# Gate and node scores moved into the attention tails, rows stored from the normalised tiles, and the first tree placed first

## The diff under test

- `gate_rows` is gone from the three stages, with the copies on ScalarE and the sums of halves on VectorE. `gate_scores` makes the scores alone, two matmuls a tile that accumulate, in the last units of the attention stages (5 tiles before the transposes of batch 6, 9 before those of batch 7, the last 2 behind them; in the third attention by blocks of 4 tiles), and VectorE moves them out of PSUM at the end of the attention stage.
- In the first two attentions each batch's rows are stored to DRAM from the normalised tile xs, one DMA a batch; the next normalisation waits for it. The last batch is normalised on VectorE. In the second attention those stores stand between the loads of the context.
- The third attention's normalised rows are written straight into the tiles that the tree stage scatters from.
- The placing of rows in the tree stage is done for the first tree alone, then for the other two; the scatters of the first tree wait for the first part only.
- The three bfloat16 parts of the leaf biases are made on 96 partitions instead of 6 and brought into their place through DRAM.

```diff
-T_CHOSEN, T_PLACED, T_STEPS = 10, 33, 36
+T_CHOSEN, T_FIRST, T_PLACED, T_STEPS = 10, 33, 52, 55
...
-        strip = [sb(f"strip{i}", [P, P + 2 * g]) for i, g in enumerate(NGATE_OF)]
+        gate_w = [sb(f"gate_w{i}", [P, KD, g]) for i, g in enumerate(NGATE_OF)]
...
-        def gate_rows(pe, i, g_in, r_full):
+        def gate_scores(pe, i, bank, first, tiles):
 
             g = NGATE_OF[i]
-            for t in range(NT):
-                if t >= 8 and t % 4 == 0:
-                    pe.wait_ge(g_in, 2 * (t // 4 - 1))
-                tile = slice(t * P, (t + 1) * P)
-                pe.matmul(ps[:, t % 8, 0:P + g], xnT[:, 0, tile], strip[i][:, g:], start=True, stop=True)
-                pe.matmul(ps[:, t % 8, P + g:2 * (P + g)], xnT[:, 1, tile], strip[i][:, 0:P + g], start=True, stop=True).then_inc(r_full, 1)
-
-        def row_halves(i, t):
-
-            return ps[:, t % 8, 0:2 * (P + 2 * NGATE_OF[i])].rearrange("p (k c) -> p k c", k=KD)[:, :, 0:P]
-
-        def gate_halves(i, q):
-
-            g = NGATE_OF[i]
-            return (ps[:, q % 2 * 4:q % 2 * 4 + 4, P + k * g:P + (k + 1) * g] for k in range(KD))
+            for t in tiles:
+                for k in range(KD):
+                    ins = pe.matmul(ps[:, bank, (t - first) * g:(t - first + 1) * g], xnT[:, k, t * P:(t + 1) * P], gate_w[i][:, k, :],
+                                    start=(k == 0), stop=(k == KD - 1))
+            return ins
 
...
+            score_bank = d_bank("WO", NBATCH - 2)
...
-                    if l == 1:
-
+
+                    def store_rows(b):
+                        sp.wait_ge(xs_in, b + 1)
+                        sp.dma_start(a["xg"][b * SEQ:(b + 1) * SEQ].rearrange("(t p) d -> p t d", p=P), xs[:, :, :]).then_inc(rows_sent, 16)
+
+                    if l == 0:
                         for b in range(NBATCH):
+                            store_rows(b)
+                    else:
+                        for b in range(NBATCH):
+                            if b >= 4:
+                                store_rows(b - 4)
                             wait(sp, v_in, b)
                             sp.dma_start(ts[:, :, :], a["ctx"][b * SEQ:(b + 1) * SEQ].rearrange("(t p) d -> p t d", p=P)).then_inc(ld_v, 16)
+                        for b in range(NBATCH - 4, NBATCH):
+                            store_rows(b)
 
...
-                    def normal(b):
+                    def reciprocal_deviation(b):
 
                         pool.wait_ge(link, 6 * (b + 1))
                         pool.tensor_tensor(sm[:, 7, 0:2], sm[:, 6, 0:2], mhalf[:, 0:2], ALU.pow).then_inc(rstd, 1)
+
+                    def normal(b):
+
                         pool.wait_ge(rstd, b + 1)
                         if b:
                             pool.wait_ge(a_full, a_no["LNT", b - 1] + 1)
+                            pool.wait_ge(rows_sent, 16 * (NBATCH * l + b))
                         for t in range(2):
                             ins = pool.tensor_scalar(xs[:, t, :], x_of(b)(t), sm[:, 4, t:t + 1], sm[:, 7, t:t + 1], ALU.subtract, ALU.mult)
                         ins.then_inc(xs_in, 1)
...
-                            normal(b)
+                            reciprocal_deviation(b)
+                            if b < NBATCH - 1:
+                                normal(b)
...
+                    last = NBATCH - 1
+                    dve.wait_ge(rstd, last + 1)
+                    dve.wait_ge(a_full, a_no["LNT", last - 1] + 1)
+                    dve.wait_ge(rows_sent, 16 * (NBATCH * l + last))
+                    for t in range(2):
+                        ins = dve.tensor_scalar(xs[:, t, :], x_of(last)(t), sm[:, 4, t:t + 1], sm[:, 7, t:t + 1], ALU.subtract, ALU.mult)
+                    ins.then_inc(xs_in, 1)
+                    dve.wait_ge(scored, 1)
+                    scores = ps[:, score_bank, 0:NT * NGATE_OF[l]].rearrange("p (t e) -> p t e", e=NGATE_OF[l])
+                    if l == 0:
+                        dve.tensor_copy(logit[:, :, :], scores).then_inc(score_in, 1)
+                    else:
+                        dve.tensor_tensor(logit[:, :, 0:E1], scores, small[:, 0:E1].unsqueeze(1).broadcast_to([P, NT, E1]), ALU.add).then_inc(score_in, 1)
+                    dve.wait_ge(score_in, 1)
...
+                        if b == NBATCH - 2:
+                            pe.wait_ge(d_free, d_no["WO", b] + 1)
+                            pe.wait_ge(a_free, a_no["LNT", b - 1] + 1)
+                            gate_scores(pe, l, score_bank, 0, range(5))
+                        elif b == NBATCH - 1:
+                            pe.wait_ge(a_free, a_no["LNT", b - 1] + 1)
+                            gate_scores(pe, l, score_bank, 0, range(5, 2 * b))
                         if b is not None:
                             normal_T(b)
+                    pe.wait_ge(a_free, a_no["LNT", NBATCH - 1] + 1)
+                    gate_scores(pe, l, score_bank, 0, range(2 * NBATCH - 2, 2 * NBATCH)).then_inc(scored, 1)
...
-                    for q in range(4):
-                        dve.wait_ge(r_in, 4 * q + 4)
-                        low, high = gate_halves(l, q)
-                        dve.tensor_copy(lg[:, 4 * q:4 * q + 4, :], low).then_inc(gate_in, 1)
-                        dve.wait_ge(gate_in, 2 * q + 1)
-                        dve.tensor_tensor(lg[:, 4 * q:4 * q + 4, :], lg[:, 4 * q:4 * q + 4, :], high, ALU.add).then_inc(gate_in, 1)
-                    if l == 1:
-                        dve.wait_ge(gate_in, 8)
-                        dve.tensor_tensor(lg, lg, small[:, 0:E1].unsqueeze(1).broadcast_to([P, NT, E1]), ALU.add).then_inc(gate_in, 1)
-                    dve.wait_ge(gate_in, 8 + l)
...
-                    for e in (0, 1, 6, 7):
+                    for e in (0, 1, 6, 7, 4, 5):
                         load_second(e)
-                    sp.wait_ge(r_in, NT)
-                    sp.dma_start(a["xg"][0:T].rearrange("(t p) d -> p t d", p=P), x_rows).then_inc(sent, 16)
...
-                    for t in range(NT):
-                        act.wait_ge(r_full, t + 1)
-                        act.activation(x_rows[:, t, :].rearrange("p (k c) -> p k c", k=KD), row_halves(l, t), ACT.Identity).then_inc(r_in, 1)
...
-                    gate_rows(pe, l, gate_in, r_full)
-                    pe.wait_ge(r_in, NT)
-                    pe.wait_ge(gate_in, 8)
...
-                        nrm[blk % 2].result_on_act(act, blk // 2, 0, lambda t: xs4[blk % 2][:, t, :], x_of(blk))
+                        act.wait_ge(pre, 2 * min(blk + 1, NB - 1) + 1)
+                        nrm[blk % 2].result_on_act(act, blk // 2, 0, lambda t: x_row(blk * 4 + t)[:, 0:D], x_of(blk))
...
+                    for blk in range(NB):
+                        dve.wait_ge(scored, blk + 1)
+                        part = 4 * TREES * NODES
+                        own = lambda x: x.rearrange("p (t j) -> p t j", j=TREES * NODES)
+                        dve.tensor_tensor(own(raw[:, blk * part:(blk + 1) * part]), own(ps[:, SCORE_BANK[blk], 0:part]),
+                                          small[:, E1:].unsqueeze(1).broadcast_to([P, 4, TREES * NODES]), ALU.add).then_inc(score_in, 1)
+                    dve.wait_ge(score_in, NB)
...
+                    def node_scores(blk):
+                        pe.wait_ge(xT_in, 2 * blk + 2)
+                        gate_scores(pe, 2, SCORE_BANK[blk], 4 * blk, range(4 * blk, 4 * blk + 4)).then_inc(scored, 1)
...
+                    pe.wait_ge(q_in, 2 * NB)
+                    pe.wait_ge(c_in, 2 * NB)
+                    node_scores(0)
+                    node_scores(1)
                     turn(NB - 2)
+                    node_scores(NB - 2)
                     turn(NB - 1)
+                    node_scores(NB - 1)
...
-            b2x = probT_flat[0:NFLAG, 0:NPAIR * D]
-            b2_mid, b2_low = (prob_flat[0:NFLAG, i * NPAIR * D // 2:(i + 1) * NPAIR * D // 2].bitcast(BF16) for i in range(2))
+            B2W = P
+            B2P = NFLAG * NPAIR * D // B2W
+            b2x = probT_flat[0:B2P, 0:B2W]
+            b2_room_of = [prob_flat[0:B2P, i * B2W // 2:(i + 1) * B2W // 2] for i in range(3)]
+            b2_part = [x.bitcast(BF16) for x in b2_room_of]
...
-                    raw = chB.rearrange("p t l -> p (t l)")[:, 0:LT * NODES]
-                    part_of = NT // 4 * TREES * NODES
-                    nb = small[:, E1:].unsqueeze(1).broadcast_to([P, NT // 4, TREES * NODES])
-                    for q in range(4):
-                        rq = raw[:, q * part_of:(q + 1) * part_of].rearrange("p (t j) -> p t j", j=TREES * NODES)
-                        low, high = gate_halves(2, q)
-                        dve.wait_ge(r_in, 4 * q + 4)
-                        dve.tensor_tensor(rq, low, nb, ALU.add).then_inc(gate_in, 1)
-                        dve.wait_ge(gate_in, 2 * q + 1)
-                        dve.tensor_tensor(rq, rq, high, ALU.add).then_inc(gate_in, 1)
-                    dve.wait_ge(gate_in, 8)
...
```

(137 more changed lines are left out.)

48 lines of the change are left out of this document (4 added, 44 removed).

## The computation

```python
x = x + tanh(g_xattn[0]) * L0_xattn(layernorm(x), ctx)   # 16 heads, causal softmax
x = x + tanh(g_ffn[0])   * L0_ffn(layernorm(x))          # top 2 of 8 experts (x @ Wg), plus a shared one
x = x + tanh(g_xattn[1]) * L1_xattn(ctx, layernorm(x))   # 16 heads, softmax
x = x + tanh(g_ffn[1])   * L1_ffn(layernorm(x))          # argmax of 4 experts (x @ Wg + bg)
x = x + tanh(g_xattn[2]) * L2_xattn(layernorm(x), ctx)   # no softmax, layer norm behind it
x = x + tanh(g_ffn[2])   * L2_ffn(layernorm(x))          # three trees, then attention
x = x + tanh(g_xattn[3]) * L3_xattn(layernorm(x), ctx)   # one head, padded keys
x = x + tanh(g_ffn[3])   * L3_ffn(layernorm(x))          # expert 0 alone
...
def _fff(xf, node_w, node_b, w1, b1, w2, b2):            # each of q, k, v in L2_ffn
    cur = zeros(N)
    for _ in range(4):                                   # 15 nodes, 16 leaves of width 64
        cur = 2 * cur + 1 + (einsum('nd,nd->n', xf, node_w[cur]) + node_b[cur] >= 0)
    sel = one_hot(cur - 15, 16)
    hidden = relu(einsum('nd,ldh->lnh', xf, w1) + b1) * sel.T[:, :, None]
    return einsum('lnh,lho->no', hidden, w2) + sel @ b2
```

## Where the time went without the edit

| what | us |
|---|---|
| time, median of 3 (lowest, highest) | 1544.42 (1541.49, 1549.04) |
| the profiled execution's own time; its span | 1549.25; 1547.5 |
| TensorE, VectorE, ScalarE, GpSimd busy | 1387.5 (90%), 683.4 (44%), 660.2 (43%), 507.0 (33%) |
| mean granted TensorE clock, share of full | 0.948 |
| last normalisation of the second attention, GpSimd, 2 tiles (L634) | 847.46 to 849.88 |
| its transposes on TensorE (L332), idle 6.19 before | 850.03 |
| last out-projection of the first attention (L919), 8 matmuls | 3.63 |
| the same in the second attention | 1.89 |
| tree stage: first instruction of TensorE | 1132.90 |
| its first row scattered; its third tree's last | 1160.82; 1225.45 |

### Its profile

The page is one execution under the profiler, slowest core; times in us unless marked ns, Lnnn a source line. Parts: engine busy times, 40 slices in busy tenths (PEclk is TensorE's granted clock), DMA queues, the critical chain, the costliest instruction groups (busy, mean ns, idle before and its releaser), DMA issues. The chain is left out here.

```text
span 1547.5 us, 28992 instructions
## 1 busy us (share of the span) xinstructions
PE 1387.5 (90%) x9586; PEld 1121.6 (72%) x9587; DVE 683.4 (44%) x2234; ACT 660.2 (43%) x1482; POOL 507.0 (33%) x563
## 2 busy tenths in 40 slices
PE   5999987999999999979997999986677988888798
PEld 3567765789999997647775889984455776666687
DVE  4666733400000003557772510015852655448885
ACT  3255543144444443226664344434243444335452
POOL 4355541022222221033322122215407744322530
PEclk9799998999999999969999999996889999899899
DMA  9600004545665654000000956540034876110000
GB/s 287 168 1 2 2 2 163 177 153 194 212 194 195 210 192 135 28 7 22 15 15 1 290 182 206 198 139 1 1 134 151 273 245 215 51 55 1 1 28 27
DMA packets 114273, 176.92 MB, mean 114 GB/s; under 512 B 20571, under 2 KB 90861, under 8 KB 113529
## 3 DMA queue, kind: packets, MB, share of 16 engines
q1 hardware_dynamic: 103999, 147.40, 30.1%
q0 software_dynamic: 10176, 28.24, 5.1%
HBM read 136.21 MB, written 39.35 MB: 113 GB/s over the span
## 5 line engine op out<-in xcount | busy, mean ns | idle before, releaser
L1442 ACT ACTIVATE kT<-ps,b_sb 128x128 f32<-128x128 f32 x312 | 114.6, 367 | 155.8 <-PE ps L1557 134.7
L718 ACT ACTIVATE wbuf<-ps 128x512 f32<-128x512 f32 (+1 forms) x256 | 123.6, 542 | 84.7 <-PE ps L963 84.2
L1557 PEld LDWEIGHTS ps<-qT,wbuf 128*128 128x128 f32 x1248 | 145.4, 192 | 3.9 <-issue 1.9
L1557 PE MATMUL ps<-qT,wbuf 128*128 128x128 f32 x1248 | 145.7, 275 | 1.7 <-issue 1.7
L1567 PE MATMUL ps<-L0f_second,kT 128*128 x624 | 141.1, 379 | 0.0
L277 POOL TENSOR_TENSOR sm<-sm,mhalf 128x4 f32<-128x4 f32 (+1 forms) x40 | 43.1, 1079 | 261.4 <-DVE sm L272 261.4
L1567 PEld LDWEIGHTS ps<-L0f_second,kT 128*128 128x128 f32 x624 | 115.5, 190 | 14.1
L963 PE MATMUL ps<-nmT_r,sel_r 32*128 32x256 f32 (+1 forms) x512 | 110.1, 425 | 0.0
L765 DVE CUSTOM_DVE_ANT_0 ps<-ps,ts 128x128 f32<-128x128 f32 (+1 forms) x256 | 83.1, 390 | 46.1 <-PE ps L939 46.1
L768 DVE TENSOR_REDUCE nmax<-ps 128x2 f32<-128x512 f32 x128 | 80.4, 683 | 31.8 <-PE ps L939 30.7
L1385 POOL DMA_INDIRECT qT<-expert_rows,rowt x39 | 38.0, 974 | 149.2 <-PE ps L1546 106.5
(11 more groups left out here) (457 smaller groups left out, 3150.6 us busy)
## 6 DMA issues: line engine op xcount, KB each, us to landing
wbuf<-in_L_w SPq DMA_DIRECT2D x66, 1024.0 KB, 10.2
tree_rows<-rt SPq DMA_DIRECT2D x3, 3151.0 KB, 24.1
prob<-tree_rows SPq DMA_DIRECT2D x69, 137.0 KB
tree_outputs<-probT SPq DMA_DIRECT2D x69, 128.0 KB
L0f_second<-in_L_w SPq DMA_DIRECT2D x8, 1024.0 KB, 9.2
ts<-in_L_b SPq DMA_DIRECT2D x58, 128.0 KB, 3.2
wbuf<-in_L_rec SPq DMA_DIRECT2D x3, 2048.0 KB, 10.0
expert_rows<-vbuf SPq DMA_DIRECT2D x2, 2048.0 KB, 9.0
```

The lines of the kernel that those rows point to most:

```text
L718: act.activation(PT[:, k, :, q0:], ps[:, a_bank("ST", b, k), :].rearrange("p (h s) -> p h s", h=2)[:, :, q0:], ACT.Exp, scale=scale).then_ ...
L1442: act.activation(hs[:, f, :], hidden(f), func, bias=b1_sb[:, v, f:f + 1]).then_inc(h_in, 1)
L1557: ins = pe.matmul(hidden(f), first[v][:, kk, f * P:(f + 1) * P], xgT[:, kk, :], start=(kk == 0), stop=(kk == KD - 1))
```

## Timing with the edit

The kernel now needs 0.76% less time.

The kernel after takes 1532.18 us (median of 7 runs, 1525.55 to 1536.80), the kernel before 1543.76 us (median of 7). The ratio is 0.9924 with a 95% interval of 0.9901 to 0.9946: 0.76% faster, 11.7 us. The forecast was 1519 us, with a range up to 1531. The runs after spread over 11 us, those before over 8, all of them in the fast state.

A forecast was written before the change was run, and what follows sets the result against it. TensorE (90% busy) was taken to bound the kernel. Net savings of 7.5 us in the first expert stage, 7 in the second and 10.5 in the tree stage summed to 25 us, so 1519 us, range 1509 to 1531.

The forecast's parts named there:

- the 14.5 forecast: Both expert stages: deleting the opening passes saves 7.5 us net in the first and 7 in the second.
- 7 us net of what the tail adds: Second expert stage: the 10.5 us opening pass goes; after the longer tail and slow-clock start, 7 us are saved.
- to grow by 1.4 us: Attention tails: scores delay an out-projection about 1.7 us and add 1.3; normalisation on VectorE gives back 1.6.
- nine tiles of scores filling an idle wait at 0.46 us a tile: Attention tails: nine score tiles fit the idle wait for the last batch, 0.46 us each at full clock, twice at half.
- 2 us for a slow start of the real matmuls: Expert stages: the slow clock that the deleted pass had hidden falls on the first real matmuls, about 2 us.
- Forecast 10.5 us: Tree stage: gathered rows arrive 13.5 us sooner, less 3 us for node scores in the tail; net 10.5 us.
- forecast 42: Tree stage: the first gathered rows arrive near 42 us into the stage instead of 55.5.
- the estimate was 3: Tree stage: placing the first tree alone, on a third of the columns, is 3 us shorter.
- not 3: Third attention's tail: the node scores cost 3 us.
- The feared way: Second attention: row stores between context loads stall its batches 4 us each, 32 us in all, giving 1551 us; no separate chance.

The follow-up runs named there:

- tree part alone: The kernel before with only the change's third-attention and tree-stage work, expert stages keeping `gate_rows`: 1538.35 us, ratio 0.9948 (0.9928 to 0.9968).
- second profile of the whole change: The whole change run again, unedited, on the same chip as the kernel with both edits: 1531.51 us, ratio 0.9907 to the kernel before.
- both edits: The whole change with gate score matmuls of the first two attentions widened by 128 columns and third-attention weights loaded at the second attention's start: 1513.10 us, ratio 0.9801.

## Afterwards

### Why the prediction was wrong

**The result in one sentence.** 0.76% faster instead of 1.6%: the two parts that act on the expert stages gave about 4 us instead of the 14.5 forecast (whole change 0.9924, tree part alone 0.9948), because the deleted pass in the second one had hidden a load of weights, and because the narrow score matmuls (4 or 8 columns) that replace it ran at the lower clock, with the work around them.

**The main cause: a load behind the deleted pass.** The forecast said that in the second expert stage the 10.5 us pass goes and TensorE starts that much earlier, 7 us net of what the tail adds. The step that failed is the silent one, that nothing else would end later than the pass. The 1 MB of weights that the stage's first real matmul reads is loaded at the stage's own start. In the trace before it landed near 861.6 us, with the pass running to 862.30 and the first real matmul at 863.23, so no row named it. With the pass gone, TensorE sat idle 9.04 us for it and began at 862.96. Loading it one stage earlier, with nothing else changed, cut that idle time to 1.34 us and took the kernel from a ratio of 0.9924 to 0.9847, about 12 us (intervals 0.9901 to 0.9946 and 0.9820 to 0.9874); the same move in the kernel before gave 1.0002. Of the 12 us, 7.7 are this wait by the rows, and that is what the load is shown to cost; the rest can be spread between runs. In a second profile of the whole change the wait was 9.32 us. The load had been in the trace before as a line of the DMA queue; I costed the pass by what ended it and never asked what would end next.

**The second cause: the clock in the tails.** The forecast took the tail of each attention (the work of its last batches) to grow by 1.4 us, with nine tiles of scores filling an idle wait at 0.46 us a tile, and 2 us for a slow start of the real matmuls. This term was mis-sized: from the last eight transposes of `prob` to TensorE's last work in the stage, the first tail grew by 3.2 us and the second by 7.8 (17.8 and 13.1 us before, 21.0 and 20.9 after); in the second profile of the unedited change they grew by 0.9 and 4.1. Second attention and second expert stage together came out 14.7 us worse than forecast; 7.7 of these are the load and 6.4 this tail (3.7 lower in the second profile). The 0.46 us is right at full clock: the first five tiles took 2.30 us. But the nine took 7.7 us, 0.85 each, filled the wait and ran past it; the out-projection of the last batch in the second attention went from 1.89 to 3.62 us; and the first 16 real matmuls of the first expert stage took 10.11 us instead of 7.10. The granted clock was 0.59 and 0.54 over the two tails, close to the lower of its levels. I had treated the slow clock as a fixed toll that moves with the work. It depends on what the added work is: with every gate score matmul of the first two attentions widened from 4 or 8 to 132 or 136 columns, the same number of instructions ran at a granted clock of 1.00, the nine tiles took 4.33 and 4.21 us, the 16 real matmuls 7.10 us again, and the kernel stood at 0.9836, 0.88% below the change as made; the tails then changed by -2.8 and +1.0 us, the second close to the 1.4 forecast. In both profiles of the unedited change the clock was down in both tails (0.59 and 0.54; 0.63 and 0.70). Narrow matmuls are not the only way down, though: without them, in the kernel before, the first tail's last out-projection already took 3.63 us, and the second's took 1.89 us in one profile and 2.44 in another. What the wide ones show is that the clock can stay at 1.00 through both tails.

The Trainium skill, "TensorE: Matmul & The Clock Gate", section "What's actually happening", says that the lower clock is the default and activity releases it. By that rule the filled tails should have kept the clock up; the traces agree only for the wide matmuls. TensorE's busy column read 17.63 us of 19.60 in the slow tail and 10.89 us of 13.60 in the fast one, so here the fuller column went with the lower clock.

**The tree stage: right in mechanism, and in size within the noise.** Forecast 10.5 us; the part alone measured 8.0 us (ratio 0.9948, interval 0.9928 to 0.9968, which is 5 to 11 us). The first scatter came 13.9 us into the stage instead of 27.9, and the first gathered rows after 41.2 us (forecast 42) instead of 55.5. Most of that is the deleted pass: from the start of VectorE's walk to the first scatter it took 13.9 us instead of 15.1. The first tree's placement itself was 3.1 us shorter (5.7 us instead of 8.9; the estimate was 3), but 2 of these went to a slower copy before it (1.36 us instead of 0.21) and a wait for TensorE's counts (0.84). The third attention, to its end, took 73.8 us instead of 69.7 (to the start of the pass before), so its node scores cost 4.1 us, not 3: the last eight tiles took 3.64 us for each four, where the first eight together took 3.67.

**The feared way did not occur.** The strongest way to the other side had been that the stores of the rows, issued between the loads of the context, stall the second attention's batches by 4 us each. The second attention's first seven batches ran with an unchanged shift: the residual of its first batch came at 718.64 after and 723.59 before, that of its seventh at 830.37 and 835.34, 4.95 and 4.97 us apart. The stores cost these batches nothing, and the second attention's loss came behind the seventh batch, but for 0.5 us before the first residual.

**What stays open.** With both edits the kernel took 1513.1 us, ratio 0.9801 (0.9764 to 0.9839) against 0.9907 for the change as made on the same chip. That is 16 us, less than the 25 us that the single gains sum to (12 for the early load, 13.5 for the wide matmuls), though the rows of its one profile, of its fastest run, show both losses gone. Over the two attentions and the two expert stages that the edits touch, both together gained 25 us against one profile of the unedited change and 19 against the other, where the two single gains sum to 28 and 16. So the two gains add as far as the traces can tell, and the whole time, with intervals of 3 to 6 us either way, does not decide it. That the clock is down in the tails with narrow matmuls (three profiles) and up with wide ones (two) is shown; why it stays down over the whole tail in one run and comes back in part in another is not.

### What to carry to other kernels

When a stage's opening work is deleted, list every transfer issued at that stage's start and its landing; what landed during the deleted work without a wait is the next thing to wait for, and belongs one stage earlier. Score or gate matmuls with a few columns were not a free filler here: look at the granted clock before and after them, and at the dense work that follows. A saving read from one pair of traces, stage by stage, carries the spread of single runs (6 us in this tree stage), so a part that matters is better timed alone.

### What the runs showed of the hardware that was not expected

- Matmuls with more columns took less time in the same place: 36 with 8 columns 7.69 us, 36 with 136 columns 4.33 us, with a granted clock of 0.50 over the first (measured from 234.7 to 247.3) and 1.00 over the second. At full clock the width cost almost nothing: 20 with 8 columns 2.30 us, 20 with 136 columns 2.48 us.
- The granted clock of one stretch differs between runs of one kernel. With the narrow scores unchanged, it was 0.54 over the second tail in one profile and 0.70 in another, and the nine tiles took 7.68 and 5.08 us.
